# Vision transformer block with a product-key expert layer: inverse roots in three parts, ScalarE and VectorE work reordered in the attention loop, query weights transposed in the prologue

**Profiler page.** One profiled execution on the slowest core, in us unless ns is written; L12 is line 12 of the kernel. 1 busy time (PEld: TensorE's weight loads), 2 busy tenths in 40 slices (PEclk: granted clock), 3 DMA queues, 4 the chain that ended last, 5 costly groups with the idle time before them and its releaser, 6 DMA issues.

```text
span 576.6 us, 18201 instructions
## 1 busy us (share of the span) xinstructions
PE 525.6 (91%) x7684; PEld 466.7 (81%) x7684; DVE 431.7 (75%) x1333; ACT 305.0 (53%) x744; POOL 186.3 (32%) x135
## 2 busy tenths in 40 slices
PE   5968699999999988889977796999999999999987
PEld 3957587888888877768866585999999999998987
DVE  0734368888888884475489999989898999997530
ACT  1529866888888886320345543454545454543320
POOL 0020424444444443223200603433342443516050
PEclk9975679999999998999989787999999999999999
DMA  7995000000000001000000000000000000000000
GB/s 291 370 430 181 2 0 1 2 2 2 1 2 2 1 1 39 1 0 1 2 1 3 1 3 2 3 13 3 13 2 13 2 14 2 13 6 11 11 3 19
DMA packets 8312, 21.15 MB, mean 37 GB/s; under 512 B 1340, under 2 KB 6588, under 8 KB 7720
## 3 DMA queue, kind: packets, MB, share of 16 engines
q1 hardware_dynamic: 7224, 18.33, 8.6%
q10 hardware_dynamic: 1008, 1.68, 0.8%
HBM read 18.82 MB, written 1.18 MB: 35 GB/s over the span
## 4 chain that ended last, share of the span: by engine, by line
PE 62%; DVE 22%; issue 7%; POOL 5%; ACT 2%; DMA 1%; SPq 0%; DVEq 0%; POOLq 0%; ACTq 0%
PE ps L638 11%; PE ps L329 9%; PE ps L585 7%; PE ps L386 6%; PE ps L352 5%; DVE act_h L1420 4%; PE ps L567 3%; DVE onehot_lo L1395 3%; PE ps L366 3%; PE ps L377 3%; PE ps L622 3%; PE ps L524 2%; PE ps L404 2%; DVE best_i L1324 2%; PE ps L340 2%
## 5 line engine op out<-in xcount | busy, mean ns | idle before, releaser
L638 PE MATMUL ps<-ah,tables 128*128 128x128 f16 x1152 | 103.3, 221 | 0.9 <-DVE hT L1426 0.7
L585 PE MATMUL ps<-xh,tables 128*128 128x128 f16 x1152 | 99.8, 220 | 2.4 <-ACT act_h L909 2.4
L638 PE MATMUL ps<-al,tables 128*128 128x128 f16 x576 | 99.4, 220 | 0.2 <-issue 0.2
L585 PE MATMUL ps<-xl,tables 128*128 128x128 f16 x576 | 98.3, 220 | 0.0
L585 PEld LDWEIGHTS ps<-xh,tables 128*128 128x128 f16 x1152 | 89.7, 99 | 4.1 <-ACT act_h L909 2.7
L638 PEld LDWEIGHTS ps<-ah,tables 128*128 128x128 f16 x1152 | 89.9, 99 | 1.8 <-issue 0.8
L1569 POOL TENSOR_TENSOR al<-act_h,ah 128x1024 f16<-128x1024 f32 x36 | 75.5, 2128 | 42.7 <-ACT ah L917 42.7
L909 ACT ACTIVATE act_h<-ps,hscale 128x512 f32<-128x512 f32 x72 | 49.2, 687 | 48.4 <-PE ps L585 48.4
L743 ACT ACTIVATE sm<-sm,nmax 108x108 f32<-108x108 f32 x176 | 65.2, 374 | 11.6 <-DVE nmax L1048 11.6
L1488 POOL TENSOR_TENSOR rinv<-rmsv,half_neg 108x16 f32<-108x16 f32 x11 | 31.9, 2899 | 97.0 <-DVE rmsv L1025 97.0
L1420 DVE SCALAR_TENSOR_TENSOR act_h<-ps,ascale,act_h 128x512 f32<-128x512 f32 x72 | 49.5, 744 | 16.5 <-PE ps L622 16.5
(11 more groups left out here) (170 smaller groups left out, 1034.9 us busy)
## 6 DMA issues: line engine op xcount, KB each, us to landing
tables<-in_down SPq DMA_DIRECT2D x1, 4096.0 KB, 28.7
tables<-in_up SPq DMA_DIRECT2D x1, 4096.0 KB, 36.6
xT<-in_x_t SPq DMA_DIRECT2D x6, 576.0 KB, 11.4
wq<-in_ffn_wq SPq DMA_DIRECT2D x1, 2048.0 KB, 23.8
out<-hT SPq DMA_DIRECT2D x9, 128.0 KB, 2.2
wq<-in_wq ACTq DMA_DIRECT2D x1, 1024.0 KB, 10.2
wo<-in_wo SPq DMA_DIRECT2D x1, 1024.0 KB, 18.3
tokw<-in_tok_w SPq DMA_DIRECT2D x6, 128.0 KB, 9.6
```

Source lines behind the costliest of these rows:

```text
L585: last = mm(ps[:, k % 2, i * 128:(i + 1) * 128], halves[:, k, part * WN + w0:part * WN + w0 + 128], x[:, f, ds(t * 128, 128)], start=f == ...
L638: last = mm(ps[:, 6 + f, 0:128], halves[:, WCH + 1 + c // HG, part * WN + w0:part * WN + w0 + 128], a[:, buf, c, :], start=c == 0 and n == ...
```

**Old kernel.**

- time, median of 3 runs: 574.36 us (570.41 to 574.53)
- the profiled execution's own time: 578.45 us
- its span: 576.6 us
- PE / DVE / ACT / POOL busy: 91% / 75% / 53% / 32%
- PEclk, slices 4 to 8 of 40 (43 to 115 us): 5, 6, 7, 9, 9

**Task.**

```python
h = tok(x)                                   # patches @ W.T + b + pos
h = h + attn(layernorm(h))
h = h + ffn(layernorm(h))

# attn: 16 query heads, 4 key/value heads of 64, causal window of 16, ALiBi bias
q = rmsnorm(x @ wq.T) * qw; k = rmsnorm(x @ wk.T) * kw; v = x @ wv.T
out = softmax(q @ k.T / 8 + bias) @ v @ wo.T

# ffn: queries with batch norm, top 8 of 64 x 64 keys per head, then the experts
q = batchnorm(x @ w_q); sim = q . keys; indices = topk(sim_x + sim_y)
out = sum(softmax(scores) * gelu(x . down[indices]) * up[indices])
```

**Change tried.** The inverse roots of a group are taken in three parts (8, 8 and 5 numbers) instead of two (16 and 5), each as soon as its sums are scaled. VectorE sums and scales the first part ahead of the bias of the group before, and normalises the first two parts ahead of its copy of the attention output. ScalarE splits both tables' pieces in one place, ahead of the exponentials, and copies v before the last two of the four sets of exponentials instead of after one of them. The query weights' transposes and their copies move from the end of the attention to the place before its first step; they use PSUM banks 6 and 7, and the first step waits for all eight copies. One semaphore of the expert layer is merged with another.

```diff
@@ TensorE
             pe.wait_ge(ld_wo, 16)
 
+            def weight_transposes(r):
+
+                if r == 0:
+                    pe.wait_ge(ld_wq2, 16)
+                    pe.wait_ge(biased, KV_HEADS)
+                if r > 1:
+                    pe.wait_ge(wqt_copied, r - 1)
+                for n in range(4):
+                    last = nc.tensor.transpose(ps[:, 6 + r % 2, n * 128:(n + 1) * 128], wq2[:, 2 * r + n // 2, n % 2, :], ident[:])
+                last.then_inc(wqt_ready, 1)
+
+            for r in range(NC2 // 2):
+                weight_transposes(r)
+
             def attention_step(i, first=False, projections=True, means=True):
 
                 if first:
-                    pe.wait_ge(biased, KV_HEADS)
+                    pe.wait_ge(wqt_copied, NC2 // 2)
...
             pe.wait_ge(vare_ready, NG)
-            for r in range(NC2 // 2):
-                weight_transposes(r)
             token_tile(0)
@@ ScalarE
             square_d(2)
             copy_v(1)
+            for r in range(NC2 // 2):
+                copy_weights(r)
             square_table(5)
...
                 elif projections:
                     table_high(i - 1, 0)
+                    table_high(i - 1, 1)
                 exps(i + 1, 0)
...
                 copy_o(i)
+                if projections:
+                    copy_v(i + 2)
                 exps(i + 1, 3)
                 if means:
                     square_d(i + 3)
-                if projections:
-                    copy_v(i + 2)
                 exps(i + 1, 2)
-                if projections and not first:
-                    table_high(i - 1, 1)
...
-            for r in range(NC2 // 2):
-                copy_weights(r)
             copy_pt(NG - 1)
@@ VectorE
                 if projections:
                     layer_norm_variance(g + 1)
+                if projections and g:
+                    rms_sums(g + 1, 0)
+                    rms_values(g + 1, 0)
                 add_bias(g, 0)
...
                 if projections:
-                    rms_sums(g + 1, 0)
+                    if not g:
+                        rms_sums(g + 1, 0)
+                        rms_values(g + 1, 0)
                     rms_sums(g + 1, 1)
-                    rms_values(g + 1, 0)
+                    rms_values(g + 1, 1)
                 if last is not None:
                     copy_pt(last)
                 if projections:
                     rms_sums(g + 1, 2)
-                    rms_values(g + 1, 1)
+                    rms_values(g + 1, 2)
...
                 if first:
                     table_sums()
+                if projections:
+                    normalise_qk(i + 2, range(2))
                 copy_o(i)
                 if means:
                     centre(i + 3)
                 if projections:
-                    normalise_qk(i + 2)
+                    normalise_qk(i + 2, range(2, 3))
@@ GpSimd
-                P.tensor_tensor(rinv[:, 0:HEADS], rmsv[:, 0:HEADS], half_neg[0:GT, 0:HEADS], ALU.pow).then_inc(rinv_ready, 1)
-                pool.wait_ge(rmsv_ready, g * 2 + 2)
-                P.tensor_tensor(rinv[:, HEADS:NQK], rmsv[:, HEADS:NQK], half_neg[0:GT, HEADS:NQK], ALU.pow).then_inc(rinv_ready, 1)
+                for part in range(3):
+                    pool.wait_ge(rmsv_ready, g * 3 + part + 1)
...
+                    heads = (slice(0, 8), slice(8, HEADS), slice(HEADS, NQK))[part]
+                    P.tensor_tensor(rinv[:, heads], rmsv[:, heads], half_neg[0:GT, heads], ALU.pow).then_inc(rinv_ready, 1)
```

More of the change, by code:

```diff
@@ L263, in vit_block @@
         zs_ready, zi_ready, gate_ready, gate_high, gate_low = (sem(n) for n in ("zs_ready", "zi_ready", "gate_ready", "gate_high", "gate_low"))
-        pickab_ready, ranks_ready, mask_ready, masked_ready, key_ready = (sem(n) for n in ("pickab_ready", "ranks_ready", "mask_ready", "masked_ready", "key_ready"))
+        pickab_ready, ranks_ready, mask_ready, key_ready = (sem(n) for n in ("pickab_ready", "ranks_ready", "mask_ready", "key_ready"))
         expert_ready, elohi_ready, digits_ready = (sem(n) for n in ("expert_ready", "elohi_ready", "digits_ready"))
@@ L460, in _ @@
             attention_step(NG - 2, projections=False, means=False)
[L463 to L471, removed]
             def token_tile(t):
@@ L487, in covariance_tile @@
                 pe.wait_ge(xn_ready, t + 1)
-                if t == 0:
-                    pe.wait_ge(wqt_copied, NC2 // 2)
                 for f in range(FC):
@@ L724, in copy_v @@
             def copy_v(g):
-                act.wait_ge(rinv_ready, g * 2 + 2)
+                act.wait_ge(rinv_ready, g * 3 + 3)
                 if g > 2:
@@ L807, in _, with copy_weights @@
             exps(0, 2)
+            def copy_weights(r):
+                act.wait_ge(wqt_ready, r + 1)
+                A(wqT[:, 2 * r:2 * r + 2, :].rearrange("p c d -> p (c d)"), ps[:, 6 + r % 2, :], ACT.Copy).then_inc(wqt_copied, 1)
             square_d(2)
             copy_v(1)
+            for r in range(NC2 // 2):
+                copy_weights(r)
             square_table(5)
@@ L843, in _ @@
             attention_step(NG - 2, projections=False, means=False)
-            def copy_weights(r):
-                act.wait_ge(wqt_ready, r + 1)
-                A(wqT[:, 2 * r:2 * r + 2, :].rearrange("p c d -> p (c d)"), ps[:, 1 + r % 2, :], ACT.Copy).then_inc(wqt_copied, 1)
             def tokens_high(t):
@@ L1010, in layer_norm_variance @@
                 if not first:
-                    dve.wait_ge(rinv_ready, g * 2)
+                    dve.wait_ge(rinv_ready, g * 3)
                 V.tensor_scalar(rmsv[:, HEADS + KV_HEADS:], ps[0:GT, 0, 256:257], LN_EPS, None, ALU.add)
@@ L1020, in rms_values, with normalise_qk @@
             def rms_values(g, part):
-                dve.wait_ge(msum_ready, g * 3 + 2 + part)
+                dve.wait_ge(msum_ready, g * 3 + 1 + part)
                 dve.wait_ge(vare_ready, g + 1)
[L1024 to L1033, removed]
+                _, h0, n = QK_PARTS[part]
+                V.tensor_scalar(rmsv[:, h0:h0 + n], msum[:, h0:h0 + n], 1.0 / HD, vare[:, 0:1], ALU.mult, ALU.add).then_inc(rmsv_ready, 1)
+            def normalise_qk(g, parts):
+                for part in parts:
+                    bank, h0, n = QK_PARTS[part]
+                    dve.wait_ge(rinv_ready, g * 3 + part + 1)
+                    if part == 0 and g:
+                        dve.wait_ge(qkt_ready, g)
+                    if part == 2:
                         dve.wait_ge(v_ready, g + 1)
@@ L1036, in normalise_qk @@
                                            spread(rinv[:, h0:h0 + n], 2, HD), ALU.mult)
-                last.then_inc(qkn_ready, 1)
+                if part == 2:
+                    last.then_inc(qkn_ready, 1)
             def add_bias(g, kv):
@@ L1103, in _ @@
             rms_sums(0, 0)
+            rms_values(0, 0)
             rms_sums(0, 1)
-            rms_values(0, 0)
+            rms_values(0, 1)
             rms_sums(0, 2)
-            rms_values(0, 1)
+            rms_values(0, 2)
             centre(1)
             centred_low(1)
-            normalise_qk(0, first=True)
+            normalise_qk(0, range(3))
             def softmax_step(g, projections=True, last=None):
@@ L1166, in _ @@
             centred_low(2)
-            normalise_qk(1)
+            normalise_qk(1, range(3))
             def attention_step(i, projections=True, means=True, first=False):
@@ L1366, in choose @@
                 dve.wait_ge(topi_kept, t + 1)
-                V.tensor_tensor(mask[:], mask[:], spread(top_i[:, t % 2], 2, TOPK), ALU.mult).then_inc(masked_ready, 1)
+                V.tensor_tensor(mask[:], mask[:], spread(top_i[:, t % 2], 2, TOPK), ALU.mult).then_inc(key_ready, 1)
                 dve.wait_ge(zi_ready, t + 1)
@@ L1370, in choose @@
                                        spread(zi[:], 2, TOPK), ALU.mult, ALU.mult).then_inc(gate_ready, 1)
-                dve.wait_ge(masked_ready, t + 1)
+                dve.wait_ge(key_ready, 2 * t + 1)
                 V.reduce_sum(key_ij[:], mask[:].rearrange("p (a h) k r -> p a (h k) r", a=2), AX.X).then_inc(key_ready, 1)
@@ L1376, in choose @@
                 V.tensor_copy(digits[:, 2, :], gate[:]).then_inc(gate_high, 1)
-                dve.wait_ge(key_ready, t + 1)
+                dve.wait_ge(key_ready, 2 * t + 2)
                 V.scalar_tensor_tensor(expert[:], key_ij[:, 0, :], float(KEYS), key_ij[:, 1, :],
@@ L1483, in inverse_roots @@
             def inverse_roots(g, first=False):
[L1484 to L1487, removed]
-                P.tensor_tensor(rinv[:, 0:HEADS], rmsv[:, 0:HEADS], half_neg[0:GT, 0:HEADS], ALU.pow).then_inc(rinv_ready, 1)
-                pool.wait_ge(rmsv_ready, g * 2 + 2)
-                P.tensor_tensor(rinv[:, HEADS:NQK], rmsv[:, HEADS:NQK], half_neg[0:GT, HEADS:NQK], ALU.pow).then_inc(rinv_ready, 1)
+                for part in range(3):
```

(6 more changed lines are left out.)

**Forecast.** The prediction took TensorE, never idle in a steady attention step at 15.6 us per group, as the bound. It summed 574.4 + 5.5 (steps) + 1 (prologue) - 1.5 (end of attention) to about 579 us, range 570 to 585.

**Effect.** New time over old: 1.0364, so slower.

The changed kernel takes 595.27 us against 574.05 us, medians of four runs each: 1.0364 times the kernel before, with a 95% interval of 1.0297 to 1.0431. It is slower, as forecast, but by four times the forecast, and outside the range of 570 to 585 us.

A forecast was written before the change was run, and what follows sets the result against it.

The forecast's parts named there:

- The step that failed: Steady attention step: VectorE sums (0.68 us) and scales (0.23 us) first squares ahead of the bias, starting it near 124.25, not 123.61 us.
- The rest of the step: Steady attention step: two TensorE stalls, about 0.4 us from the later bias and 0.3 us from two normalisations.
- The stall from the later bias: Steady step: ScalarE's copy of transposed probabilities ends near 130.5 us, TensorE wants it at 130.11: about 0.4 us stall.
- the one from two normalisations: Steady step: 1.28 us of normalisations ahead of VectorE's attention output copy, which had some 0.2 us to spare: another 0.3 us.
- the 0.7 forecast: Both stalls of a steady attention step together, 0.7 us; about 5.5 us over eight steps.
- The prologue: Before the first step: transposes fill a 4.51 us pause at ScalarE's copying pace until about 68.3 us; +1 us net.
- the 3 us that were forecast: Prologue: TensorE goes on some 3 us late, after eight transposes paced by ScalarE's copies.
- The net of 1 us: Prologue: TensorE's later start, less what a sooner end of the half clock returns, booked as +1 us.
- an earlier end of the half clock: After the prologue's pause: half clock may end sooner; ScalarE's table squares then bound the step.
- The end of the attention: Five microseconds of transposes go, but the next product waits for GpSimd's normalised probabilities: starts 1.5 us earlier, not 5.
- the -0.5 us: Moved transposes overall: +1 us net in the prologue and -1.5 us at the end of attention.

**Why the prediction was right in its direction and wrong in its size.**

- **The step that failed, and the main cause of the loss.** The prediction let VectorE sum and scale the first part of a group's squares ahead of the bias of the group before, and put the scaling at 0.23 us there. In seven steps it takes 2.00 us, because at that place it meets GpSimd's 3.08 us scaling of the probabilities and is held until that ends (128.27 against 128.25 us). The extra 1.77 us stand on the way from squares to bias, exponentials, copied probabilities and TensorE's next product: 7 x 1.77 = 12.4 of some 21 us. With that scaling alone put back behind the maxima the steps fell from 17.75 to 15.90 us, 13.0 us in seven, and the kernel from 1.0364 to 1.0159 times the kernel before, about 583 us and inside the range. With the order left as changed and GpSimd's instruction cut to 0.36 us, the scaling took 0.23 us and the steps 16.00 us.
- **The reason, by the Trainium skill.** The Trainium skill, "SBUF — State Buffer", section "Who interferes with whom", says that VectorE's tensor_scalar may use a second pair of SBUF ports which it shares with GpSimd, and that the later of the two instructions then blocks until the other has ended, while a reduction does not contend. The rows agree: 2.00 us for the scaling, 0.69 us for the reduction beside the same GpSimd instruction. The runs show the hold and what ends it, not the port.
- **The trace before already held the clue.** There one instruction of the same kind (TENSOR_SCALAR; it masks two numbers) fell beside the same GpSimd instruction, in the step in which the tables' scales are made, and took 3.03 us, until that instruction ended; the prediction did not use this row. Timeline of the kernel before, GpSimd and VectorE:

```profile
89.08 3.08 POOL L1496 TENSOR_TENSOR sm<-sm,pinv 108x1728 f32<-108x1728 f32 x1
...
89.14 3.03 DVE L1143 TENSOR_SCALAR wpow<-wpow 128x2 int32<-128x2 int32 x1 [0.81 <-POOL wpow L1508]
```

- **The rest of the step, right in kind, too large.** The stall from the later bias was put at 0.4 us and the one from two normalisations ahead of VectorE's copy of the attention output at 0.3 us per step. With the hold taken away by a short GpSimd instruction, the step was 16.0 us against 15.6 before: TensorE waited 0.21 us for the copied probabilities, and the output weights took 3.92 us instead of 3.82. The step's 0.4 us are little over half of the 0.7 forecast. The normalisations' cost grows where the first roots come late: with the first part's sum and scaling both behind the maxima, TensorE waited 0.42 us for the output copy and the step was 16.27 us.
- **The prologue, right in its mechanism, in its times by luck, and wrong in its net.** The transposes of the query weights did go at the pace of ScalarE's copies. The prediction let these run from 63.2 us, a time that no row shows, to 68.3 us. They ran from 61.88 to 68.27 us: they began earlier and took 6.4 us instead of 5.1, and the two misses cancel. The first step started at 68.32 instead of 65.18 us, the 3 us that were forecast, but executions differ in this. Counted from the first group's transposes it started after 22.9 to 24.2 us in five traces with the move and after 17.8 to 19.7 us in three without. The net of 1 us rested on 2 us given back by an earlier end of the half clock, read from one execution in which that clock lasted until about 80 us. In the trace with both the scaling and the transposes put back it was over 5 us into the step (scores in 2.71 us). With the move the first step, even at full clock, waited 1.04 us for the copied probabilities from ScalarE. From the first group's transposes to the second step, the move cost 2.8 us (42.09 against 39.30) with the early scaling in place and 5.4 us (43.13 against 37.73) without. Against the execution of the kernel before that the prediction read, moving the transposes alone even saved 1.1 us (41.85 against 42.94). So the net differs from execution to execution, and with it the stretch at half clock.
- **The end of the attention, right and then lost.** The next product of TensorE was to start 1.5 us earlier once the transposes were gone from there, and it does: with the transposes alone moved in the kernel before, it starts 18.47 us after the last step's first transposes, and 19.92 us after them in the changed kernel with the transposes alone put back, at the same clock up to there. But TensorE stands 3.35 us ahead of it, and its next two products take 4.95 us instead of 3.74: 1.2 of the 1.5 us are gone.
- **The sum.** Put back alone, the transposes took the changed kernel from 1.0364 to 1.0243; put back together with the scaling they left 1.0025 (0.9983 to 1.0066). Moved alone into the kernel before they cost 1.0050 (1.0008 to 1.0091). Their share is thus somewhere between 3 us (1.0050) and 8 us (1.0159 to 1.0025), against the -0.5 us that the prediction gave them; whether it is larger in the changed kernel, or the intervals only scatter, stays open.

**What to carry to other kernels.**

Before moving a short VectorE instruction, look at what GpSimd does at its new place: a 0.23 us scaling became 2.00 us and took TensorE's step with it, while a reduction (0.69 us) and an addition from PSUM (1.11 us) beside the same GpSimd instruction kept their times. A duration in a row holds for the neighbours it had there; look for the same kind of instruction beside the new neighbour anywhere in the trace. Clock lost in one execution is no sum to win back: look at a second one.

**What the runs showed of the hardware that was not expected.**

- A TENSOR_SCALAR of VectorE is held until GpSimd's multiplication ends (2.00 us for a scaling of eight numbers, 3.03 us for a masking of two), but not by GpSimd's inverse roots. With the scaling alone put back, a scaling of eight numbers took 0.23 us at 126.75 us, inside a 4.37 us run of three roots that had begun at 126.20 us; in the kernel before, one of four numbers took 0.23 us inside a root of 2.90 us. By the section of the Trainium skill named above, a GpSimd instruction that came first would block it; for the inverse roots the measurement says otherwise, and it decides.
- After a wait of 3.35 us TensorE's granted clock averaged 0.66 over the next 5 us, between its two levels of 1.2 and 2.4 GHz; the same two products ran at 1.00 where transposes filled the wait. Stretches of two runs, TensorE (stretch, us, busy, granted clock, DMA share, GB/s), first the kernel before with the transposes alone moved, then the changed kernel with the scaling and the transposes put back:

```profile
222.00:229.70 7.70, 4.41 (x38) 1.00 0.00 1
229.70:234.70 5.00, 4.84 (x24) 0.66 0.00 0
```

```profile
225.20:230.60 5.40, 4.76 (x39) 1.00 0.00 0
230.60:234.40 3.80, 3.41 (x27) 1.00 0.00 0
```

- The last products of the attention ran slower in some traces (3.15 us instead of 1.67 for the product with v of the last group but one) and not in others with the same order of work there. From the last step's first transposes to the first covariance product, three kernels took 30.0 us and three others 27.1 to 27.3; what decides that was not settled.
